# A layer of prefix-scan attention and a three-weight feed-forward: early orders, x rows and one addition moved

## The chip, the cores and the metric

The kernel runs on all 8 cores of one Trainium2 chip. Each core takes one of the 8 batch rows (2048 tokens of 1024 features, f32) and all the weights; the cores exchange nothing. The time is the device time of the slowest core, in us. Engines: TensorE (PE, with its weight loads as PEld), VectorE (DVE), ScalarE (ACT), GpSimd (POOL), SyncE (SP). SP, ACT and POOL also issue DMAs.

## The reference, cut

```
x = x + attn(layernorm(x));  x = x + ffn(layernorm(x))

attn(x): xn = x * rsqrt(mean(x^2) + eps)
         M  = (xn @ W_m.T).reshape(B, T, 256, 2, 2);  M /= max(norm(M), 1e-6)
         S[t] = M[t] @ M[t-1] @ ... @ M[0]              # prefix products of 2x2 matrices
         h  = (S @ v).reshape(B, T, 512)
         return x + out_scale * (h @ W_proj.T)
ffn(x):  return tanh(x @ W1 @ W2 @ W3 + bias)
```

## The kernel before

The 2048 tokens are four quarters q of 512, each of four tiles jt of 128 tokens (n = 4q + jt). Every engine's program is a list of calls written out by hand; an engine works its list strictly in order, and semaphores join the lists. PSUM is four pairs of banks that the TensorE jobs take in turn (`pe_order`, `pair_counts`): a job waits until the job four places earlier has been read out.

**First pass, per quarter.** x is loaded into a slot of `xs` (`load_first`). The moments of a tile come from VectorE (`stats_in`, bn_stats L867/L868), for quarter 3 from ScalarE (`stats_act`, L595 to L599); ScalarE makes the two reciprocal roots with Ln and Exp (`rstd`, L576/L577); VectorE makes the shift -mean*rstd (`stats_out`, L885). Scale and shift give `xn1` (`apply1`: ScalarE L585; tiles 2 and 3 of quarter 0 on VectorE L897). TensorE turns the tile (`turn`, L399), ScalarE copies it to `xnT` (`turned_out`, L605), and TensorE multiplies with the four quarters of w_scan (`scan_in`, m(q, h, ep), L413). ScalarE evicts each product twice, as it is and squared (`m_out`, L617/L621). VectorE adds the squares (`norm_add` L904, `norm_sum` L910), ScalarE makes the inverse root (`inverse`, L627/L628), VectorE multiplies (`norm_mul`, L917) and runs the scan of 2x2 products as a tree on [128, ...] tiles (`up_mul`, `up_add`, `down_mul`, `down_add`, `leaf_mul`, `leaf_add` L1034, all two-input instructions on SBUF). The quarters follow one another on VectorE.

**Weights.** W1 W2 W3 is folded into one matrix while the quarters run: `fold1` (L427, evicted by `fold1_out` L643), `fold2` (L441). The bias is split into three bf16 rows on VectorE (`split_bias`) for a matmul with ones (L471).

**Second pass.** TensorE projects (`proj`, L456), VectorE adds the residual out of PSUM (`residual`, L1061), ScalarE squares (`moments`), GpSimd makes the root with a small multiply-add and a pow (`rstd2`, L351/L354), ScalarE scales (`apply2`), SyncE turns by DMA, TensorE does the feed-forward (`ffn`, L476), ScalarE the tanh into one of four `bt` buffers (L689), VectorE the last addition x + shift + tanh (`last_add`, L1076), SyncE stores.

POOL's queue carries, in the order of `pool_program`: the tiles of x quarter 1, the quarters of w_scan (1 MB read as f32, 0.5 MB written as bf16), w_ffn1t, w_ffn2, w_ffn3, and x of quarters 2 and 3. SyncE's queue carries x of quarter 0, the second reading of x, w_proj, turns and stores. A tile is every second row of a block of 256 rows of x, so each partition of a tile reads one row of 4 KB.

Of the kernel before, what the change touches and what calls it, by code (L numbers as in the profile page):

```python
# [66 lines left out]
def build_nc():  # L67
# [135 lines left out]

# [1135 lines left out]
```

## Time and profile before

| | us |
|---|---|
| median of 2 runs (lowest to highest) | 258.2 (257.42 to 258.97) |
| the profiled execution, its time | 260.14 |
| its span on the slowest core (5) | 258.5 (cores 252.2 to 258.5) |
| busy: PE, DVE, ACT, POOL | 217.9, 200.3, 173.5, 34.3 |

The rows further down are of core 5 in this execution. A timeline row has the start in us, the length, engine, line, instruction, what it writes and reads, and in brackets how long its engine was idle before it and what ended that. Lengths of instructions in a row overlap by about 0.1 us, so the spacing of starts is the better price.

### The profile page before, as it was taken

Reading aid. Unit: us, or ns where it says so; the run is one execution under the profiler, and the core shown is the slowest. Engines: PE = TensorE matmul, PEld = TensorE weight load, DVE = VectorE, ACT = ScalarE, POOL = GpSimd, SP = SyncE. Lnnn points to the kernel's source line nnn. Section 1 sums busy time; section 2 is a strip of 40 time slices with the busy share of each in tenths; the row PEclk is TensorE's granted clock in tenths of the full one; section 3 lists DMA queues with packets and bytes.
Section 4 is the critical chain, followed back from the end, with each engine's and each line's share of the span. In section 5 each row is a group of like instructions: output and inputs, shape, how many; then the busy total and the mean of one; then the engine's idle time right before and its main releaser. Section 6 shows DMA issues by size and latency. Waiting matters only on the chain.

```text
span 258.5 us, 3632 instructions; the slowest of 8 cores (252.2 to 258.5 us)
## 1 busy us (share of the span) xinstructions
PE 217.9 (84%) x1056; PEld 100.5 (39%) x1056; DVE 200.3 (77%) x331; ACT 173.5 (67%) x250; POOL 34.3 (13%) x61
## 2 busy tenths in 40 slices
PE   0023788499999399999999999999999999999892
PEld 0022243234444144454444444444444444443340
DVE  0389705979988799988999998898999889773142
ACT  0264259925669999999957688769668673456821
POOL 2542000200010000000000042133433110021100
PEclk9999999869999979999999999999999999999999
DMA  5999999999873408808738068223976746424464
GB/s 78 249 190 194 162 179 173 172 305 255 247 125 51 74 0 302 190 0 302 113 76 324 3 219 188 43 43 63 342 206 157 209 123 181 155 114 82 127 199 162
DMA packets 30634, 41.19 MB, mean 159 GB/s; under 512 B 22419, under 2 KB 22419, under 8 KB 30230
## 3 DMA queue, kind: packets, MB, share of 16 engines
q1 hardware_dynamic: 26144, 24.13, 33.1%
q0 software_dynamic: 4176, 16.78, 30.6%
q8 instruction: 9, 0.15, 0.2%
q10 hardware_dynamic: 294, 0.05, 0.1%
q14 instruction: 11, 0.09, 0.1%
HBM read 35.70 MB, written 8.39 MB: 171 GB/s over the span
## 4 chain that ended last, share of the span: by engine, by line
PE 67%; DMA 14%; ACT 9%; issue 5%; POOL 2%; DVE 1%; ACTq 0%; DVEq 0%; SPq 0%; POOLq 0%
PE ps L413 20%; PE ps L476 17%; PE ps L441 11%; DMA ws<-w_scan 10%; PE ps L456 9%; PE ps L427 7%; DMA xs<-x 3%; PE ps L471 2%; ACT xn L597 1%; ACT xn L595 1%; DMA xnT<-w 1%; PE ps L399 1%; ACT w L659 1%; DVE xlast L1061 1%; POOL xs L332 1%
## 5 line engine op out<-in xcount | busy, mean ns | idle before, releaser
L413 PE MATMUL ps<-xnT,ws 128*128 128x512 bf16 x256 | 62.6, 403 | 8.7 <-DMA ws<-w_scan 5.6
L476 PE MATMUL ps<-w,xnT 128*128 128x512 bf16 x256 | 57.9, 379 | 2.2 <-DMA xnT<-w 2.2
L413 PEld LDWEIGHTS ps<-xnT,ws 128*128 128x128 bf16 x256 | 25.9, 103 | 42.0 <-issue 16.3
L476 PEld LDWEIGHTS ps<-w,xnT 128*128 128x128 bf16 x256 | 24.9, 98 | 32.9 <-issue 3.1
L399 PE MATMUL ps<-ident_sb,xn 128*128 128x128 bf16 x128 | 11.3, 243 | 24.7 <-ACT xn L585 22.6
L427 PE MATMUL ps<-w,w 128*128 128x512 bf16 x128 | 30.1, 392 | 0.1
L456 PE MATMUL ps<-wpb,hT 128*128 128x512 bf16 x128 | 29.9, 379 | 0.0
L441 PE MATMUL ps<-w,w 128*128 128x512 bf16 x128 | 28.8, 379 | 0.0
L617 ACT ACTIVATE ab<-ps 128x1024 f32<-128x1024 f32 x16 | 16.3, 1022 | 17.5 <-PE ps L413 17.5
L689 ACT ACTIVATE bt<-ps 128x1024 f32<-128x1024 f32 x15 | 15.1, 1011 | 10.8 <-PE ps L476 10.8
L351 POOL TENSOR_SCALAR ve<-ss 128x1 f32<-128x1 f32 x16 | 7.0, 435 | 113.0 <-ACT xn L659 69.6
L917 DVE SCALAR_TENSOR_TENSOR ab<-sq,ab 128x2048 f32<-128x2048 f32 x8 | 18.3, 2288 | 3.7 <-ACT sq L628 3.7
L399 PEld LDWEIGHTS ps<-ident_sb,xn 128*128 128x128 bf16 x128 | 9.2, 108 | 28.3 <-issue 26.4
L427 PEld LDWEIGHTS ps<-w,w 128*128 128x128 bf16 x128 | 12.7, 100 | 15.6 <-issue 2.3
L456 PEld LDWEIGHTS ps<-wpb,hT 128*128 128x128 bf16 x128 | 12.5, 98 | 15.1
L441 PEld LDWEIGHTS ps<-w,w 128*128 128x128 bf16 x128 | 12.5, 98 | 14.9
L605 ACT ACTIVATE xnT<-ps 128x1024 bf16<-128x1024 bf16 x16 | 16.2, 1020 | 2.0 <-PE ps L399 2.0
L585 ACT ACTIVATE xn<-xs,bxn,lnr 128x1024 bf16<-128x1024 f32 x14 | 17.2, 1235 | 0.5 <-DVE bxn L885 0.5
L942 DVE TENSOR_TENSOR tmp<-ab 128x1024 f32<-128x1024 f32 (+7 forms) x30 | 17.3, 577 | 0.0
L904 DVE TENSOR_TENSOR sq<-sq 128x1024 f32<-128x1024 f32 x8 | 9.8, 1224 | 8.5 <-ACT sq L621 8.3
L621 ACT ACTIVATE sq<-ps 128x1024 f32<-128x1024 f32 x16 | 16.3, 1020 | 0.0
L867 DVE BATCH_NORM_STATS2 bn<-xs 128x6 f32<-128x512 f32 x12 | 8.2, 687 | 10.3 <-DMA xs<-x 10.3
(88 smaller groups left out, 307.9 us busy)
## 6 DMA issues: line engine op xcount, KB each, us to landing
w<-w_ffn POOLq DMA_DIRECT2D x8, 512.0 KB, 8.7
xs<-x POOLq DMA_DIRECT2D x2, 2048.0 KB, 30.9
xs<-x SPq DMA_DIRECT2D x2, 2048.0 KB, 8.9
y<-xs SPq DMA_DIRECT2D x8, 512.0 KB, 3.7
xs<-x SPq DMA_DIRECT2D x4, 512.0 KB, 10.0
xs<-x POOLq DMA_DIRECT2D x4, 512.0 KB, 11.7
ws<-w_scan POOLq DMA_DIRECT2D x4, 512.0 KB, 23.1
w<-w_ffn1t POOLq DMA_DIRECT2D x2, 1024.0 KB, 35.2
```

The costliest lines, as they stand in the source:

```text
L399: mm = e.transpose(out[:, 128 * g:128 * (g + 1)], xn1[:, jt, 128 * g:128 * (g + 1)], ident[:, :])
L413: mm = e.matmul(pair("m", q, h, ep)[:, 512 * e2:512 * (e2 + 1)], ws[:, job, e2, g, :], xnT[:, q % 2, g, :], start=(g == 0), stop=(g == 7))
L427: mm = e.matmul(pair("f1", eb)[:, 512 * c:512 * (c + 1)], w2[:, eb, k, :], w1[:, k, 512 * c:512 * (c + 1)], start=(k == 0), stop=(k == 7))
L441: mm = e.matmul(pair("f2", cb)[:, 512 * f:512 * (f + 1)], w12[:, k, 128 * cb:128 * (cb + 1)], w3[:, k, 512 * f:512 * (f + 1)], start=(k == ...
L456: mm = e.matmul(pair("p", q, jt)[:, 512 * c:512 * (c + 1)], hT[:, q % 2, kt, jt // 2, 128 * (jt % 2):128 * (jt % 2 + 1)], wpb[:, kt, 512 * ...
L476: mm = e.matmul(pair("f", q, jt)[:, 512 * c:512 * (c + 1)], xnT[:, q % 2, g, 128 * jt:128 * (jt + 1)], w123[:, g, 512 * c:512 * (c + 1)], ...
L585: e.activation(xn1[:, jt, :], xs[:, SLOT1[q], jt, :], AF.Identity, bias=bxn[:, n:n + 1], scale=lnr[:, 1, n:n + 1]).then_inc(xn_ready if q ...
L605: out = e.activation(xnT[:, q % 2, :, 128 * jt:128 * (jt + 1)], src[:, 1024 * (jt % 2):1024 * (jt % 2 + 1)].rearrange("p (g c) -> p g c", ...
L617: e.activation(ab[:, q % 2, 2 * ep:2 * ep + 2, :, h, :], src[:, :].rearrange("p (e a u) -> p e a u", e=2, a=2), AF.Copy)
L621: e.activation(sq[:, h, 2 * ep:2 * ep + 2, :], src[:, :].rearrange("p (e t) -> p e t", e=2), AF.Square).then_inc(sem_free("m", q, h, ep), 1)
L917: e.scalar_tensor_tensor(m, inv.unsqueeze(1).broadcast_to([128, 4, 2, 256]), 1e6, m, OP.min, OP.mult).then_inc(normed, 1)
L942: return step(e.tensor_tensor(t, late[:, :, 1, :].unsqueeze(2).broadcast_to(shape), early[:, 1, :, :].unsqueeze(1).broadcast_to(shape), OP ...
```

## The change

- x is viewed with pairs of token rows as one row: a DMA of a half or a whole quarter has rows of 8 KB in place of 4 KB. The tiles are numbered accordingly (`column`, `proj`'s slice of hT).
- Quarter 1 of x comes as two halves of 1 MB in place of four tiles; POOL's queue begins w_scan 0, 1, half 0, w_scan 2, half 1, w_scan 3 in place of x, x, x, w_scan 0, x, w_scan 1, 3, 2. All of w_ffn2 stands ahead of x of quarter 3.
- `split_bias` moves on VectorE from between the first statistics to behind `apply1(0, 3)`. The shift of quarter 0's tiles is made on ScalarE (`shift0`, with -mean from VectorE); tiles (1,0), (1,1), (1,3) are scaled on VectorE in place of ScalarE.
- TensorE: `scan_in(0, 1, 1)` behind the turns of tiles (1,2), (1,3); `fold1(0)` and `fold1(1)` one projection later.
- ScalarE: a new order to the middle of the first pass (rows below).
- The last addition of tiles n = 0 to 7 is on GpSimd, as two instructions; `yp_ready` counts them for the store and for tanh's buffer.

```diff
-    x_v = x_d.rearrange("(q jj p par) d -> q p par jj d", q=4, jj=2, p=128, par=2)
+    x_v = x_d.rearrange("(q jj p par) d -> q p jj (par d)", q=4, jj=2, p=128, par=2)
...
 # pool_program
-            for jt in (0, 1, 2):
-                load_first(1, jt)
             load_ws(0)
-            load_first(1, 3)
-            for i in (1, 3, 2):
-                load_ws(i)
+            load_ws(1)
+            load_first(1, 0)
+            load_ws(2)
+            load_first(1, 1)
+            load_ws(3)
             load_w1(0)
             load_w1(1)
             load_w2(0)
             load_first(2)
-            load_w2(1)
+            for i in (1, 2, 3):
+                load_w2(i)
             load_first(3)
...
+            def last_add(q, jt):
+                n = 4 * q + jt
+                wait_read(e, "f", q, jt)
+                e.tensor_scalar(bt[:, n % NBT, :], bt[:, n % NBT, :], br[:, n:n + 1], None,
+                                OP.add).then_inc(shifted, 1)
+                e.wait_ge(shifted, n + 1)
+                e.tensor_tensor(xslot(q, jt), xslot(q, jt), bt[:, n % NBT, :],
+                                OP.add).then_inc(yp_ready, 1)
...
 # scalar_program
+            def shift0(jt):
+                e.wait_ge(lnr_ready, jt + 1)
+                e.activation(bxn[:, jt:jt + 1], negm[:, jt:jt + 1], AF.Copy,
+                             scale=lnr[:, 1, jt:jt + 1]).then_inc(ln_ready, 1)
...
             m_out(1, 1, 0)
-            fold1_out(1)
+            inverse(1, 0)
+            fold1_out(0)
             rstd(2, 0, 4)
+            apply1(2, 0)
             m_out(1, 1, 1)
-            stats_act(3, 0)
+            fold1_out(1)
             inverse(1, 1)
...
 # vector_program
+            for jt in range(4):
+                stats_in(0, jt, jt + 1)
+            apply1(0, 2)
+            apply1(0, 3)
+            for i in range(5):
+                split_bias(i)
+            residual_factors(0)
             stats_in(1, 0, 2)
-            split_bias(4)
             stats_out(1, 0, 2)
-            residual_factors(0)
+            apply1(1, 0)
+            apply1(1, 1)
             stats_in(1, 2, 4)
             norm_add(0, 0)
+            stats_out(1, 2, 4)
             norm_sum(0, 0)
-            stats_out(1, 2, 4)
+            apply1(1, 3)
             residual_factors(1)
...
-            last_add(0, 0)
             residual(1, 2)
             up_mul(3, 1)
             residual(1, 3)
             up_add(3, 1)
-            last_add(0, 1)
             up_mul(3, 2)
```

Three places show how instructions move. ScalarE, first pass, from the eviction of m(1,1,0) on. Here ab and sq are the two evictions of a projection, sq<-sq the inverse, w12<-ps a fold eviction, lnin and lnr the roots of a quarter, xn1 the scaled tile. Before:

```order
L627 ACTIVATE sq<-sq 128x512
L628 ACTIVATE sq<-sq 128x512
L617 ACTIVATE ab<-ps3 128x4x256
L621 ACTIVATE sq<-ps3 128x1024
L643 ACTIVATE w12<-ps0 128x1024
L576 ACTIVATE lnin<-lnin 128x2x4
L577 ACTIVATE lnr<-lnin 128x2x4
L617 ACTIVATE ab<-ps1 128x4x256
L621 ACTIVATE sq<-ps1 128x1024
L595 ACTIVATE xn,sx<-xs 128x1024
```

Now:

```order
L654 ACTIVATE ab<-ps2 128x4x256
L658 ACTIVATE sq<-ps2 128x1024
L664 ACTIVATE sq<-sq 128x512
L665 ACTIVATE sq<-sq 128x512
L680 ACTIVATE w12<-ps3 128x1024
L607 ACTIVATE lnin<-lnin 128x2x4
L608 ACTIVATE lnr<-lnin 128x2x4
L622 ACTIVATE xn1_49<-xs,bxn,lnr 128x1024
L654 ACTIVATE ab<-ps0 128x4x256
L658 ACTIVATE sq<-ps0 128x1024
L680 ACTIVATE w12<-ps1 128x1024
```

The inverse (1,0) now stands behind the eviction of m(1,1,0) and ahead of the first fold eviction, and the scaling of quarter 2's first tile ahead of the eviction of m(1,1,1); the first statistics of quarter 3 (L595) have gone further back.

ScalarE again, where quarter 3 is reached: the last statistics of quarter 3 (four instructions that read or write sx, mv), its roots and the scaling of its first tiles. Before:

```order
L605 ACTIVATE xnT<-ps3 128x8x128
L643 ACTIVATE w12<-ps2 128x1024
L605 ACTIVATE xnT<-ps3 128x8x128
L576 ACTIVATE lnin<-lnin 128x2x4
L577 ACTIVATE lnr<-lnin 128x2x4
L643 ACTIVATE w12<-ps0 128x1024
L643 ACTIVATE w12<-ps1 128x1024
L585 ACTIVATE xn1_49<-xs,bxn,lnr 128x1024 x2
```

Now:

```order
L632 ACTIVATE xn,sx<-xs 128x1024
L633 ACTIVATE mv<-sx 128x1
L634 ACTIVATE xn,ssx<-xs,mv 128x1024
L636 ACTIVATE mv<-ssx 128x1
L607 ACTIVATE lnin<-lnin 128x2x4
L608 ACTIVATE lnr<-lnin 128x2x4
L680 ACTIVATE w12<-ps1 128x1024
L622 ACTIVATE xn1_49<-xs,bxn,lnr 128x1024 x2
```

The fourth statistics, before five instructions further ahead, now stand directly ahead of the roots that need them.

GpSimd, second pass, from the load of the last quarter on (ve and r are the two steps of a root). Before:

```order
L346 DMA xlast<-x 128x4x1024
L351 TENSOR_SCALAR ve<-ss 128x1
L354 TENSOR_TENSOR r<-ve,mhalf 128x1
L351 TENSOR_SCALAR ve<-ss 128x1
L354 TENSOR_TENSOR r<-ve,mhalf 128x1
```

Now:

```order
L361 DMA xlast<-x 128x2x2048
L375 TENSOR_SCALAR bt<-bt,br 128x1024
L378 TENSOR_TENSOR xs<-xs,bt 128x1024
L365 TENSOR_SCALAR ve<-ss 128x1
L368 TENSOR_TENSOR r<-ve,mhalf 128x1
L375 TENSOR_SCALAR bt<-bt,br 128x1024
L378 TENSOR_TENSOR xs<-xs,bt 128x1024
L365 TENSOR_SCALAR ve<-ss 128x1
L368 TENSOR_TENSOR r<-ve,mhalf 128x1
```

Each root now waits behind a last addition of two 1024-wide instructions.

## Rows read from the trace of the kernel before

**Rows 1.** The page, part 4: the chain that ended last, by engine and by line
```profile
PE 67%; DMA 14%; ACT 9%; issue 5%; POOL 2%; DVE 1%; ACTq 0%; DVEq 0%; SPq 0%; POOLq 0%
PE ps L413 20%; PE ps L476 17%; PE ps L441 11%; DMA ws<-w_scan 10%; PE ps L456 9%; PE ps L427 7%; DMA xs<-x 3%; PE ps L471 2%; ACT xn L597 1%; ACT xn L595 1%; DMA xnT<-w 1%; PE ps L399 1%; ACT w L659 1%; DVE xlast L1061 1%; POOL xs L332 1%
```

**Rows 2.** Stretches of 2 us: busy us (instructions) of PE, PEld, DVE, ACT, POOL; PEclk, DMA, GB/s
```profile
16.00:18.00 2.00, 1.01 (x8) 0.78 (x8) 1.74 (x7) 1.58 (x4) 0.00 (x0) 1.00 0.88 156
...
50.00:52.00 2.00, 0.41 (x2) 0.16 (x3) 1.73 (x2) 1.52 (x3) 0.00 (x0) 0.50 0.98 184
...
54.00:56.00 2.00, 2.00 (x6) 0.76 (x5) 1.90 (x2) 0.00 (x0) 0.00 (x0) 0.50 1.03 328
```

**Rows 3.** Timeline to 50 us: start, us, instruction, [idle before <-what ended it]
```profile
27.59 6.16 PE L413 MATMUL ps<-xnT,ws 128*128 128x512 bf16 x16 [4.02 <-DMA ws<-w_scan]
...
30.47 0.69 DVE L867 BATCH_NORM_STATS2 bn<-xs 128x6 f32<-128x512 f32 x1 [1.33 <-DMA xs<-x]
...
34.49 3.61 PE L413 MATMUL ps<-xnT,ws 128*128 128x512 bf16 x16 [0.74 <-DMA ws<-w_scan]
...
39.84 7.07 PE L413 MATMUL ps<-xnT,ws 128*128 128x512 bf16 x32 [0.84 <-DMA ws<-w_scan]
...
40.24 1.23 DVE L904 TENSOR_TENSOR sq<-sq 128x1024 f32<-128x1024 f32 x1 [7.76 <-ACT sq L621]
```

**Rows 4.** Timeline of TensorE, 50 to 130 us
```profile
51.59 9.56 PE L413 MATMUL ps<-xnT,ws 128*128 128x512 bf16 x32 [3.05 <-ACT xnT L605]
...
90.49 0.76 PE L399 MATMUL ps<-ident_sb,xn 128*128 128x128 bf16 x8 [3.95 <-ACT xn L585]
91.40 4.99 PE L427 MATMUL ps<-w,w 128*128 128x512 bf16 x16
...
107.48 0.61 PE L399 MATMUL ps<-ident_sb,xn 128*128 128x128 bf16 x8
```

**Rows 5.** Timeline of VectorE, 50 to 130 us
```profile
53.38 2.29 DVE L917 SCALAR_TENSOR_TENSOR ab<-sq,ab 128x2048 f32<-128x2048 f32 x1 [1.55 <-ACT sq L628]
...
65.64 0.68 DVE L910 SCALAR_TENSOR_TENSOR sq<-sq 128x512 f32<-128x512 f32 x1
...
72.40 0.17 DVE L877 TENSOR_SCALAR lnin<-mv 128x4 f32<-128x4 f32 x1
...
75.34 0.15 DVE L885 SCALAR_TENSOR_TENSOR bxn<-mv,lnr 128x4 f32<-128x4 f32 x1
...
77.11 1.23 DVE L904 TENSOR_TENSOR sq<-sq 128x1024 f32<-128x1024 f32 x1 [0.56 <-ACT sq L621]
...
101.20 0.17 DVE L876 TENSOR_SCALAR lnin<-mv 128x4 f32<-128x4 f32 x1
```

**Rows 6.** Timeline of ScalarE, 50 to 130 us
```profile
75.06 1.02 ACT L617 ACTIVATE ab<-ps 128x1024 f32<-128x1024 f32 x1 [1.89 <-PE ps L413]
...
105.21 2.36 ACT L585 ACTIVATE xn<-xs,bxn,lnr 128x1024 bf16<-128x1024 f32 x2
```

**Rows 7.** Timelines of GpSimd at both ends, and of VectorE from 130 us
```profile
1.11 0.95 POOL L310 MEMSET brow<- 128x1024 f32 x1
...
182.86 2.43 POOL L354 TENSOR_TENSOR r<-ve,mhalf 128x1 f32<-128x1 f32 x1
...
211.07 0.55 POOL L354 TENSOR_TENSOR r<-ve,mhalf 128x1 f32<-128x1 f32 x1
...
182.58 2.29 DVE L942 TENSOR_TENSOR tmp<-ab 128x2048 f32<-128x2048 f32 x1
```

**Rows 8.** Timelines of VectorE and TensorE from 130 us
```profile
177.98 1.28 DVE L1076 SCALAR_TENSOR_TENSOR xs<-xs,br,bt 128x1024 f32<-128x1024 f32 x1 [0.91 <-ACT bt L689]
179.18 1.28 DVE L1061 SCALAR_TENSOR_TENSOR xs<-xs,s,ps 128x1024 f32<-128x1024 f32 x1
...
222.14 1.22 DVE L1034 TENSOR_TENSOR hT<-tmp 128x1024 bf16<-128x1024 f32 x1
...
224.52 5.34 PE L456 MATMUL ps<-wpb,hT 128*128 128x512 bf16 x24
```

More of the change, by code:

```diff
@@ L137, in build_nc @@
         bxn = tile("bxn", [128, 16])
+        negm = tile("negm", [128, 4])
         s1 = tile("s1", [128, 16])
@@ L154, in build_nc @@
         turned = sem("tile_turned")
-        x_in = [[sem(f"x_in{q}_{jt}") for jt in range(4)] for q in range(2)]
+        x_in = [[sem(f"x_in0_{jt}") for jt in range(4)]]
+        x_in += [[half for half in (sem("x_in1_0"), sem("x_in1_1")) for _ in range(2)]]
         x_in += [[sem(f"x_in{q}")] * 4 for q in (2, 3)]
@@ L167, in build_nc @@
         var_ready, lnr_ready, ln_ready = sem("var_ready"), sem("lnr_ready"), sem("ln_ready")
-        xn0_ready = [sem(f"xn0_ready{jt}") for jt in range(4)]
+        xn01_ready = [[sem(f"xn{q}_ready{jt}") for jt in range(4)] for q in range(2)]
         xn_ready = sem("xn_ready")
@@ L198, in sem_free, with added, rows, piece @@
             return free[at[key][0]]
+        def added(n):
+            return (yp_ready, n + 1) if n < 8 else (y_ready, n - 7)
         def xslot(q, jt):
             return (xs[:, SLOT2[q]] if q < 2 else xthird if q == 2 else xlast)[:, jt, :]
+        def rows(d_v, q, jt):
+            return d_v[q, :, jt // 2, D * (jt % 2):D * (jt % 2 + 1)]
+        def piece(t):
+            return t.rearrange("p (jj par) d -> p jj (par d)", jj=2)
+        def column(jt):
+            return 128 * (2 * (jt % 2) + jt // 2)
         def xn2(n):
@@ L378, in pool_program @@
             load_last()
-            for n in range(6, 16):
+            for n in (6, 7, 8, 9):
+                last_add(0, n - 6)
+                rstd2(n)
+            last_add(1, 0)
+            rstd2(10)
+            last_add(1, 1)
+            rstd2(11)
+            last_add(1, 2)
+            last_add(1, 3)
+            for n in range(12, 16):
                 rstd2(n)
@@ L674, in tanh @@
                 if n == 15:
[L676 removed]
+                    e.wait_ge(*added(n - NBT))
                     for c in range(2):
@@ L875, in stats_in @@
                 sl = slice(4 * q + lo, 4 * q + hi)
+                if q == 0:
+                    e.tensor_scalar(negm[:, sl], mv[:, sl, 0], -1.0, None, OP.mult)
                 e.tensor_scalar(lnin[:, 0, sl], mv[:, sl, 1], EPS_LN, None, OP.add)
@@ L893, in residual_factors, with apply1 @@
                                             OP.mult, OP.mult))
-            def apply1(jt):
-                e.wait_ge(ln_ready, jt + 1)
-                e.tensor_scalar(xn1[:, jt, :], xs[:, SLOT1[0], jt, :], lnr[:, 1, jt:jt + 1],
-                                bxn[:, jt:jt + 1], OP.mult, OP.add).then_inc(xn0_ready[jt], 1)
+            def apply1(q, jt):
+                n = 4 * q + jt
+                e.wait_ge(ln_ready, n + 1)
+                if q >= 1:
+                    e.wait_ge(turned, n - 3)
+                e.tensor_scalar(xn1[:, jt, :], xs[:, SLOT1[q], jt, :], lnr[:, 1, n:n + 1],
+                                bxn[:, n:n + 1], OP.mult, OP.add).then_inc(xn01_ready[q][jt], 1)
             def norm_add(q, h):
```

140 lines of the change are left out of this document (55 added, 85 removed), and 4 rows, old and new, of the table order.

## The prediction

> **What bounds the kernel now.** I read three views in this order. The chain of waits first: TensorE is 67% of the path that ended last, DMA 14% (10 of it the quarters of w_scan), ScalarE 9% [rows 1]. So it is TensorE's matmuls, and at two places what they wait for. The timeline then shows the places. Up to 39.84 us TensorE starts each of the first scan projections (L413) on a quarter of w_scan, at 27.59, 34.49 and 39.84 [rows 3]. It then waits 3.05 us for ScalarE's copies before 51.59, and 3.95 for ScalarE's scaling of quarter 2 before 90.49, since ScalarE's order has three statistics of quarter 3 ahead of it [rows 4]. From 91.40 to the projection of the last quarter at 224.52 no idle stands before a TensorE group [rows 4, 8]. VectorE is the other full engine: it is idle until 40.24, where the first norm addition (L904) starts after 7.76 us of waiting; I call this moment A. From A it runs with short waits only (the longest in my rows 1.55 at 53.38) to the last addition of the scan at 222.14, which ends at 223.36, 1.2 us before TensorE uses it [rows 3, 5, 8]. So whatever moves A, or makes VectorE's chain longer, moves the end; TensorE's time saved ahead of that chain is given back.
>
> **The start: −4 us.** The split of the bias, five instructions, leaves the first statistics and stands before the second quarter's; the three-instruction shift of the first tiles goes to ScalarE, and two tiles of quarter 1 are scaled on VectorE. All this lies ahead of A, where VectorE idles 7.76 us [rows 3], and costs nothing; uncovered, the five and two instructions, the widest as long as a 1.2 us addition, would be up to 7 us. What sets A in the change is another thing: the second half of x's quarter 1, now fifth on POOL's queue, whose statistics stand ahead of the first norm addition in VectorE's order. Before it lands, x quarter 0 (2 MB), three quarters of w_scan (1 MB read each) and x quarter 1 (2 MB) have to: 7 MB. Before the change 6 MB had landed at 34.49 and 8 MB at 39.84 [rows 3], so 7 MB by about 37; the statistics of two tiles (four at 0.69 and three small ones) take 3.1 more, and A stays at about 40. That is the bound without gain: 0. The other bound is the rate of x. In 16 to 18 us, when the tiles of 4 KB rows run, 156 GB/s land, in 54 to 56, in a whole quarter of x, 328 [rows 2]: 2.1 MB in 13.4 or 6.4 us, at most 7 us. The halves have rows of 8 KB like the w_scan quarters, of which two landed in 5.35 us (34.49 to 39.84), so I take more than half of it: A at 36.2, −4, with 0 to −7 for the range. The loads of w_ffn1t, w_ffn2 and the later quarters stand behind the same bytes as before and are hidden: nothing of theirs is in the waits of rows 4.
>
> **The middle: +7.3 us.** Here the order of ScalarE decides, counted from A. Before, norm_mul of the second half is at 53.38, A+13.1; the change puts the eviction of the next projection, (1,0,0), ahead of the inverse it needs, and I get A+14.5 (third and fourth tile scaled by A+2.7, turned, projected by A+6.9; ScalarE meanwhile an inverse, an eviction and two copies, to A+7.6; next projection to A+11.1; its eviction 2.0, Ln and Exp 1.4. A projection of 16 matmuls is 3.5, half of the 39.84 row, a copy of 128x1024 on ScalarE 1.0 and a scaling 1.2 [rows 3, 6]). VectorE's order after this is the same as before, so its distances hold: the norm sum at 65.64 and the shift of quarter 2 at 75.34 come 12.3 and 22.0 us later [rows 5], now at A+26.8 and A+36.5. ScalarE now asks for both in its own order earlier: the inverse (1,0) stands before the first fold eviction, and rstd and scaling of quarter 2 before the eviction of projection (1,1,1). It waits for the one, then for the other, about 15 us in sum, with all the later work queued behind: the eviction ends at A+39.8, and the second norm addition, before at 77.11 = A+36.9, starts at A+40.0, +3.1.
> From there ScalarE has 30.15 us of work without a gap before, 75.06 to 105.21 [rows 6]. The same work, with one fold eviction more (1.0) and a wait of 1.4 for the second norm sum, starts now at A+36.75: the scaling of quarter 3 could start at A+69.2. But the fourth statistics of quarter 3, early before, now is almost the last of it, at A+68. VectorE's rstd input of quarter 3, at 101.20 = A+61 before, waits for it, then adds the two halves (2.4 us) and only then writes the shift. So scaling ends, and the turn of quarter 3 on TensorE starts, at A+72.0; before it was 107.48 = A+67.2 [rows 4]: +4.8. TensorE has been out of work since A+63.5. After such a hole the rows show a granted clock of 0.50 (50 to 52 us), 1.2 GHz of 2.4, and 32 matmuls took 9.56 us instead of 7.07 [rows 2 to 4]: +2.5. Bounds: +2, if half of ScalarE's wait is made up and the clock stays up; +9, if it falls twice. The holes up to 91 us are in this sum: they are gone, and the wait for quarter 3 stands in their place.
>
> **The end: +9.6 us.** Eight last additions (1.20 us from start to start [rows 8]) leave VectorE: 9.6 us less. Each becomes two instructions on GpSimd, a tensor_scalar and a tensor_tensor of 128x1024 f32, between the small pow instructions that ScalarE's second scaling waits for. The trace has no such pair. Its nearest row is a memset of that size, 0.95 us, which only writes [rows 7]: 1.9 us a pair is the lower bound; one stream at a time (two, and three) gives 4.75, the upper. I take 3.0: two reads of the second one after the other, 8 pairs, 24 us. The Trainium skill, "GPSIMD Engine Reference", section 3.1, has 4497 ns for a two-input add of 2048 f32, by which my estimate would be 2.25 + 0.95 = 3.2 a pair and 26 us.
> What they do to VectorE is the main question. The trace shows one direction: a pow of 128x1 takes 0.55 us alone, and 2.43 at 182.86, where it ends 0.42 after VectorE's tensor_tensor of 182.58 does [rows 7]. GpSimd gets no read in while VectorE's two-input instruction runs. Bounds: 0, if this is one-sided; all of GpSimd's time, if VectorE is held likewise. I take the second, since a resource that one holds for a whole instruction is nearest to one that either holds. The Trainium skill, "SBUF — State Buffer", section "Who interferes with whom", says the same of a VectorE instruction with two SBUF inputs against a GpSimd one that reads: whoever issues first keeps the shared ports for its whole length. By that rule moving work between these two engines gains nothing; the 2.43 us row agrees for one side, and no row shows the other.
> From 177.98 to 223.36 VectorE works 45.4 us [rows 8]. Without the eight it is 35.8, with 24 us of being held 59.8; half of the six residual additions (1.2 each, one input from PSUM) lie under GpSimd's time, −3.6: 56.2, or 10.8 longer. The cover between the end of the scan and its projection is 1.2 [rows 8]: +9.6. If VectorE isn't held it is ready early and TensorE, full up to 224.52, takes nothing from it: 0. The upper end, at 4.75 a pair, is +23.6. The tail behind 224.52 keeps its instructions and its order.
>
> **Sum.** The profiled execution took 260.1 us (span 258.5): 260.1 − 4 + 7.3 + 9.6 = 273.0. It lies 1.9 above the median of the runs, 258.2; there it is 271.
>
> **Rivals.** (1) VectorE isn't held: 258.2 − 4 + 7.3 = 261.5. For it: no row shows VectorE stretched beside GpSimd; against it: no GpSimd instruction there is long. 258 to 266. (2) The other side: ScalarE's new order keeps TensorE fed. If TensorE runs without a hole from (1,0,0), at A−4+7.6 = 43.8, then 13 groups of 3.5 and four turns of 0.5 bring it to quarter 3's turn at 91, 17 us ahead of 107.48; with VectorE not held and half of these kept, 258.2 − 8.5 to −17, say 247. For it: the hole before 90.49 is ScalarE's, and the statistics that made it move back [rows 4]; against it: the 22.0 us of VectorE's own work before quarter 2's shift. It decides at quarter 2's first turn: at A+35 or before, this rival holds; at A+40, it has fallen. (3) The 8 KB rows bring nothing, the change doing there what it says to no effect: A at 40, 275. That a pow on GpSimd now stands behind a last addition, 3 to 5 us later, and ScalarE's second scaling behind the pow, is no rival by itself: the scaling runs several tiles ahead of its matmul.
>
> **Chances and range.** As forecast 0.42 (264 to 279 us); (3) 0.14; (1) 0.22; (2) 0.22. A measurement of this kernel tells 2%, 5.2 us, from no change: over 263.4 is slower, under 253.0 faster. (2) is faster nearly whole, 0.21; (1) is mostly within 2%, with a little slower: same 0.21; the rest slower, 0.58. The range from 250 to 279 leaves out most of (2) and the top of the POOL bound, 2 in 10.
>
> **What would show it.** The first L904 addition (now L944) on VectorE at 36 us: at 40 the rows bring nothing. ScalarE idle for about 15 us between A+20 and A+37, waiting for VectorE, and TensorE idle about 8 us before the first turn of quarter 3: if not, the middle is wrong. VectorE's 2048-element tensor_tensor instructions next to GpSimd's additions longer than 2.3 us or with gaps before them, and the scan's last addition about 10 us further behind: if not, the end is, and the time is that of rival 1.

## The result, and the profile after

The changed kernel takes 272.27 us (median of nine executions, 271.86 to 286.48) beside 258.13 for the kernel before on the same chips (257.42 to 258.97). The ratio is 1.0549, with a 95% interval of 1.0531 to 1.0566: slower by 14.1 us. Its profiled execution took 271.86 us, span 270.2 on core 2, which is 11.7 more than the profiled one of before. In a few executions of any of these kernels some cores ran at a lower clock, as in the one of 286.48; these are left out of every ratio and comparison below.

The page after, part 1 (busy us, share of the span, instructions), part 4 (the chain that ended last, by engine) and three groups of part 5 (busy us, mean ns, idle time ahead):

```profile
PE 220.9 (82%) x1056; PEld 101.0 (37%) x1056; DVE 213.3 (79%) x326; ACT 170.1 (63%) x251; POOL 79.7 (29%) x75
...
PE 32%; DVE 27%; issue 18%; ACT 16%; DMA 4%; DVEq 1%; ACTq 0%; SPq 0%
...
L375 POOL TENSOR_SCALAR bt<-bt,br 128x1024 f32<-128x1024 f32 x8 | 24.9, 3117 | 0.1
...
L378 POOL TENSOR_TENSOR xs<-xs,bt 128x1024 f32<-128x1024 f32 x8 | 20.8, 2601 | 1.2
...
L703 ACT ACTIVATE nb<-nm,r 128x1 f32<-128x1 f32 x16 | 4.6, 289 | 22.0 <-POOL r L368 22.0
```

The chain was two thirds TensorE [rows 1]; VectorE, 1% before, is now 27% of it. GpSimd, 34.3 us before, is busy 79.7: the sixteen new instructions alone are 24.9 + 20.8 = 45.7 us, so 5.7 us a tile. VectorE has eight long additions less and is busy 13.0 us longer. L703 is where ScalarE waits for the root that GpSimd makes: 22.0 us in sum.

The start and the middle. Timeline of the changed kernel, by engine (start, us, instruction, idle before it and what ended that):

```profile
30.25 0.16 DVE L922 SCALAR_TENSOR_TENSOR bxn<-mv,lnr 128x2 f32<-128x2 f32 x1 [2.94 <-ACT lnr L608]
32.04 0.69 DVE L900 BATCH_NORM_STATS2 bn<-xs 128x6 f32<-128x512 f32 x1
35.21 1.23 DVE L944 TENSOR_TENSOR sq<-sq 128x1024 f32<-128x1024 f32 x1
...
49.93 2.29 DVE L957 SCALAR_TENSOR_TENSOR ab<-sq,ab 128x2048 f32<-128x2048 f32 x1 [2.66 <-ACT sq L665]
...
75.23 1.23 DVE L944 TENSOR_TENSOR sq<-sq 128x1024 f32<-128x1024 f32 x1 [2.26 <-ACT sq L658]
...
103.29 0.17 DVE L911 TENSOR_SCALAR lnin<-mv 128x4 f32<-128x4 f32 x1 [4.44 <-ACT mv L636]
```

```profile
62.84 0.63 ACT L664 ACTIVATE sq<-sq 128x512 f32<-128x512 f32 x1 [7.35 <-DVE sq L950]
...
69.07 0.21 ACT L607 ACTIVATE lnin<-lnin 128x8 f32<-128x8 f32 x1 [3.97 <-DVE lnin L912]
...
72.07 1.24 ACT L622 ACTIVATE xn<-xs,bxn,lnr 128x1024 bf16<-128x1024 f32 x1 [2.48 <-DVE bxn L922]
...
77.36 0.63 ACT L664 ACTIVATE sq<-sq 128x512 f32<-128x512 f32 x1 [1.31 <-DVE sq L950]
```

```profile
75.38 1.01 PE L430 MATMUL ps<-ident_sb,xn 128*128 128x128 bf16 x8 [4.66 <-ACT sq L658]
...
107.40 1.01 PE L430 MATMUL ps<-ident_sb,xn 128*128 128x128 bf16 x8 [8.32 <-ACT xn L622]
108.20 5.51 PE L444 MATMUL ps<-xnT,ws 128*128 128x512 bf16 x16
113.56 0.61 PE L430 MATMUL ps<-ident_sb,xn 128*128 128x128 bf16 x8
```

A, the first norm addition, is at 35.21 (40.24 before, [rows 3]). Ahead of it VectorE waits 2.94 us for ScalarE's roots; for the second half of x (32.04) it does not wait. The second half's norm_mul is at 49.93 = A+14.7. ScalarE idles 7.35 + 3.97 + 2.48 = 13.8 us for VectorE up to A+36.9, and 1.31 more for the second norm sum. The turn of quarter 3 starts at 107.40 = A+72.2, behind a hole of 8.32 us; before it was 107.48 [rows 4]. The sixteen matmuls behind it take 5.51 us for 3.62 further on. Two stretches of 5 us show the clock there, and at the last projections (the number behind POOL's busy time is the granted clock, 0.50 being 1.2 GHz of 2.4):

```profile
105.00:110.00 5.00, 2.60 (x13) 1.52 (x14) 4.87 (x8) 4.03 (x5) 0.00 (x0) 0.50 0.00 0
235.00:240.00 5.00, 4.53 (x15) 1.80 (x16) 5.00 (x4) 0.34 (x1) 3.35 (x2) 0.67 0.27 78
```

At 113.56 TensorE stands 2.2 us behind the kernel before, where this turn was at 111.38, although its A was 5.0 us earlier.

The end. GpSimd, VectorE and TensorE, and a row of TensorE before:

```profile
180.56 2.86 POOL L375 TENSOR_SCALAR bt<-bt,br 128x1024 f32<-128x1024 f32 x1
183.58 2.48 POOL L378 TENSOR_TENSOR xs<-xs,bt 128x1024 f32<-128x1024 f32 x1
```

```profile
180.69 3.15 DVE L980 TENSOR_TENSOR P<-ab 128x2048 f32<-128x2048 f32 x1
183.76 4.44 DVE L982 TENSOR_TENSOR tmp<-ab 128x2048 f32<-128x2048 f32 x1
...
207.75 2.38 DVE L982 TENSOR_TENSOR tmp<-ab 128x64 f32<-128x64 f32 x1
...
229.68 3.37 DVE L1116 SCALAR_TENSOR_TENSOR xthird<-xthird,br,bt 128x1024 f32<-128x1024 f32 x1
...
233.04 2.06 DVE L1074 TENSOR_TENSOR hT<-tmp 128x1024 bf16<-128x1024 f32 x1
```

```profile
171.88 1.89 PE L487 MATMUL ps<-wpb,hT 128*128 128x512 bf16 x8
...
208.60 0.59 PE L502 MATMUL ps<-bias,ones 128*128 128x512 bf16 x2 [1.17 <-ACT bt L726]
...
221.33 3.61 PE L507 MATMUL ps<-w,xnT 128*128 128x512 bf16 x16 [0.48 <-DMA xnT<-w]
...
227.08 3.61 PE L507 MATMUL ps<-w,xnT 128*128 128x512 bf16 x16 [1.71 <-DMA xnT<-w]
235.47 6.74 PE L487 MATMUL ps<-wpb,hT 128*128 128x512 bf16 x24 [4.77 <-DVE hT L1074]
```

```profile
169.70 1.89 PE L456 MATMUL ps<-wpb,hT 128*128 128x512 bf16 x8
```

Beside GpSimd's tensor_scalar (180.56, 2.86 us) VectorE's tensor_tensor of 2048 elements takes 3.15 us, beside its tensor_tensor (183.58) 4.44; alone it took 2.29 [rows 7]. One of 64 elements lasts 2.38 us at 207.75. The scan's last addition ends at 235.10; before it ended at 223.36 [rows 8]. TensorE waits 1.17 + 0.48 + 1.71 us for late tiles and then 4.77 for the scan, and the last projections, at a mean clock of 0.67, take 6.74 us instead of 5.34 [rows 8]. Seven projections of 8 matmuls stand ahead of them in all these kernels; I call the start of the first of the seven the mark (171.88, and 169.70 before). From the mark to the last projections it is 63.6 us, before 54.8: 8.8 more. From there to the end of the span it is 34.7, before 34.0.

### The profile page after: what moved, and what is told of

Its sections match the earlier page's. It is cut to its first block, busy times and chain, and to the rows that moved or that the text cites. A ratio compares the mean times of both kernels' runs of the same rounds, so it can differ in the third digit from the quotient of the medians.

```text
span 270.2 us, 3653 instructions; the slowest of 8 cores (268.4 to 270.2 us)
## 1 busy us (share of the span) xinstructions
PE 220.9 (82%) x1056; PEld 101.0 (37%) x1056; DVE 213.3 (79%) x326; ACT 170.1 (63%) x251; POOL 79.7 (29%) x75
## 4 chain that ended last, share of the span: by engine, by line
PE 32%; DVE 27%; issue 18%; ACT 16%; DMA 4%; DVEq 1%; ACTq 0%; SPq 0%
PE ps L444 12%; PE ps L472 10%; PE ps L487 4%; PE ps L507 4%; DVE tmp L982 4%; ACT xnT L642 3%; DMA xs<-x 3%; DVE S L1051 2%; DVE tmp L1043 2%; DVE bn L900 2%; DVE bn L901 2%; ACT xn L634 2%; ACT xn L622 2%; ACT sq L658 2%; DVE ab L1023 2%
## 5 line engine op out<-in xcount | busy, mean ns | idle before, releaser
L444 PE MATMUL ps<-xnT,ws 128*128 128x512 bf16 x256 | 61.8, 399 | 3.1 <-ACT xnT L642 3.1
L365 POOL TENSOR_SCALAR ve<-ss 128x1 f32<-128x1 f32 x16 | 10.2, 638 | 88.0 <-ACT xn L696 75.2
L487 PE MATMUL ps<-wpb,hT 128*128 128x512 bf16 x128 | 31.3, 392 | 4.8 <-DVE hT L1074 4.8
L458 PE MATMUL ps<-w,w 128*128 128x512 bf16 x128 | 31.1, 402 | 0.0
L472 PE MATMUL ps<-w,w 128*128 128x512 bf16 x128 | 28.8, 379 | 0.0
L375 POOL TENSOR_SCALAR bt<-bt,br 128x1024 f32<-128x1024 f32 x8 | 24.9, 3117 | 0.1
L982 DVE TENSOR_TENSOR tmp<-ab 128x1024 f32<-128x1024 f32 (+7 forms) x30 | 21.6, 719 | 0.0
L378 POOL TENSOR_TENSOR xs<-xs,bt 128x1024 f32<-128x1024 f32 x8 | 20.8, 2601 | 1.2
L487 PEld LDWEIGHTS ps<-wpb,hT 128*128 128x128 bf16 x128 | 12.8, 100 | 21.2 <-issue 7.2
L703 ACT ACTIVATE nb<-nm,r 128x1 f32<-128x1 f32 x16 | 4.6, 289 | 22.0 <-POOL r L368 22.0
L472 PEld LDWEIGHTS ps<-w,w 128*128 128x128 bf16 x128 | 12.5, 98 | 14.9
L345 POOL DMA_DIRECT2D w<-w_ffn x4 | 2.1, 536 | 53.8 <-PE ps L458 53.8
L1051 DVE TENSOR_TENSOR S<-tmp 128x4 f32<-128x4 f32 (+7 forms) x32 | 14.2, 443 | 3.0
```

Of the source, the lines that this page charges most:

```text
L375: e.tensor_scalar(bt[:, n % NBT, :], bt[:, n % NBT, :], br[:, n:n + 1], None, OP.add).then_inc(shifted, 1)
L378: e.tensor_tensor(xslot(q, jt), xslot(q, jt), bt[:, n % NBT, :], OP.add).then_inc(yp_ready, 1)
L444: mm = e.matmul(pair("m", q, h, ep)[:, 512 * e2:512 * (e2 + 1)], ws[:, job, e2, g, :], xnT[:, q % 2, g, :], start=(g == 0), stop=(g == 7))
L458: mm = e.matmul(pair("f1", eb)[:, 512 * c:512 * (c + 1)], w2[:, eb, k, :], w1[:, k, 512 * c:512 * (c + 1)], start=(k == 0), stop=(k == 7))
L472: mm = e.matmul(pair("f2", cb)[:, 512 * f:512 * (f + 1)], w12[:, k, 128 * cb:128 * (cb + 1)], w3[:, k, 512 * f:512 * (f + 1)], start=(k == ...
L487: mm = e.matmul(pair("p", q, jt)[:, 512 * c:512 * (c + 1)], hT[:, q % 2, kt, jt % 2, 128 * (jt // 2):128 * (jt // 2 + 1)], wpb[:, kt, 512 ...
```

## The experiments

**Each part alone: e1 and e2.** e1 undoes the additions on GpSimd, e2 makes that part alone.

```diff
 # e1, in the changed kernel (vector_program; pool_program keeps only rstd2)
             leaf_add(2)
+            last_add(0, 0)
             residual(1, 2)
...
 # e2, in the kernel before: the changed kernel's last_add in pool_program, the same eight lines off VectorE
```

> The changed kernel with one part undone: the eight last additions are on VectorE again, at their places of before; start, ScalarE's order and everything else as changed. Theory (GpSimd's pairs hold VectorE, about 3.0 us for each of eight, and that is the whole loss at the end): 260 to 261 us, since TensorE stood 2.2 us behind the kernel before after the middle (fold2 at 121.80 for 119.63); the scan's last addition ends near 225.5, no VectorE two-input instruction is longer than alone (2048 elements 2.3 us). Rival (the loss lies in the first pass, GpSimd's additions use time that was free): 270 us or more, the scan's end near 235.

> The kernel before with one part of the change alone: the eight last additions are on GpSimd as two instructions each. Theory (they hold VectorE by themselves): 267 to 269 us, 8.8 us more for the scan's end and up to 1.4 for TensorE's lower clock behind the wait; VectorE's 2048-element tensor_tensor beside a pair 3 to 4.5 us. Rival (they cost only because the changed first pass leaves VectorE no slack): 260 us or less.

e1 took 261.99 us, ratio 1.0136 (1.0099 to 1.0172); e2 269.64, ratio 1.0419 (1.0389 to 1.0449). TensorE in e1, and VectorE and TensorE in e2:

```profile
225.32 5.34 PE L478 MATMUL ps<-wpb,hT 128*128 128x512 bf16 x24
```

```profile
180.90 4.44 DVE L965 TENSOR_TENSOR tmp<-ab 128x2048 f32<-128x2048 f32 x1
...
232.56 7.89 PE L479 MATMUL ps<-wpb,hT 128*128 128x512 bf16 x24 [4.59 <-DVE hT L1057]
```

Without the additions on GpSimd the last projections start at 225.32 with no wait; with them alone they start behind 4.59 us of waiting for the scan, in a program whose first pass is that of before. So the parts add up: the additions cost about 4.1%, all the rest together 1.4%. e1 lies 1.0 us above its 260 to 261, e2 0.6 above its 267 to 269.

**ScalarE's order: e3 and e4.** Both have the additions on VectorE and differ from e1 in ScalarE's list alone. e3 has the order of before, fitted to the new order on TensorE; e4 is a list of its own.

```diff
 # e3 against e1, scalar_program from m_out(1, 0, 1)
             m_out(1, 1, 0)
-            inverse(1, 0)
             fold1_out(0)
+            inverse(1, 0)
+            m_out(1, 1, 1)
+            fold1_out(1)
             rstd(2, 0, 4)
-            apply1(2, 0)
-            m_out(1, 1, 1)
-            fold1_out(1)
+            stats_act(3, 0)
             inverse(1, 1)
+            apply1(2, 0)
+            stats_act(3, 1)
+            turned_out(2, 0)
+            stats_act(3, 2)
...
 # e4 against e1, the same place
+            fold1_out(0), m_out(1, 1, 1), inverse(1, 0), fold1_out(1), fold1_out(2),
+            rstd(2, 0, 4), fold1_out(3), apply1(2, 0), stats_act(3, 0), inverse(1, 1), ...
```

> As the first run here (additions on VectorE), and ScalarE's order of before from the eviction of m(1,0,1) to the scaling of quarter 3: three statistics of quarter 3 early, the roots of quarter 2 ahead of its scaling by three calls, m(1,1,0) ahead of the first fold's eviction as TensorE's changed order needs it. Theory (the middle's loss is ScalarE's order, the start's 5 us are real): ScalarE waits less than 15 us between 55 and 78, quarter 3's first turn near 102.4 (35.2 + 67.2), 253 to 254 us. Rival (VectorE's own chain eats the 5 us whatever ScalarE's order is): 258 to 260 us.

> As the first run here, with an order of ScalarE made from the trace: the eviction of m(1,1,1) and three fold evictions stand ahead of what waits for VectorE's roots, the first statistics of quarter 3 right behind the first scaling of quarter 2, the other three between its turns. Theory: the second norm addition of quarter 1 no longer waits (72.9 for 75.23), turn of quarter 2 at 73.4 for 75.38, TensorE's hole before quarter 3's first turn 8.3 us shorter or at a full clock, that turn at 101 to 103: 252 to 254 us. If the middle's loss were not ScalarE's order: 258 to 260 us as in the first run.

e3 took 253.88 us, ratio 0.9822 (0.9798 to 0.9845), faster than the kernel before by 1.8%; e4 254.80, ratio 0.9856 (0.9827 to 0.9884), 0.8 us above its 252 to 254. VectorE and TensorE in e3:

```profile
35.51 1.22 DVE L935 TENSOR_TENSOR sq<-sq 128x1024 f32<-128x1024 f32 x1
```

```profile
77.92 1.01 PE L421 MATMUL ps<-ident_sb,xn 128*128 128x128 bf16 x8 [6.91 <-ACT xn L613]
...
102.03 0.61 PE L421 MATMUL ps<-ident_sb,xn 128*128 128x128 bf16 x8
...
219.07 5.34 PE L478 MATMUL ps<-wpb,hT 128*128 128x512 bf16 x24
```

From e1 to e3 only ScalarE's order changes, and the ratio falls by 3.1%, some 8 us. The turn of quarter 3 comes at 102.03 = A+66.5, A+72.2 in the changed kernel, and with no hole ahead of it. The first turn of quarter 2 comes later than there, at A+42.4 for A+40.2, and the kernel is faster all the same. In e4 that turn is at 72.40 = A+38.3, the earliest of all, and the turn of quarter 3 at 101.50 = A+67.4 (its A is 34.15): no gain over e3. What goes with the time is the turn of quarter 3 (102.03 and 101.50 for 107.40), which in the changed kernel stands behind quarter 3's last statistics.

**Held or late: e5, e6, e9, e10.** A GpSimd instruction can cost in two ways: VectorE's instruction beside it gets longer, or what stands behind it on GpSimd, the root that ScalarE's second scaling needs, comes late. e5 leaves the lateness and reads nothing; it leaves out the last addition of the eight tiles. e6 has one-input instructions alone and leaves out the addition of x there.

```diff
 # e5, last_add in pool_program
-                e.tensor_scalar(bt..., bt..., br..., None, OP.add)
-                e.tensor_tensor(xslot(q, jt), xslot(q, jt), bt..., OP.add).then_inc(yp_ready, 1)
+                # six times:
+                e.memset(xslot(q, jt), 1.0)
 # e6
-                e.tensor_tensor(xslot(q, jt), xslot(q, jt), bt..., OP.add).then_inc(yp_ready, 1)
+                e.tensor_scalar(xslot(q, jt), bt..., br..., None, OP.add).then_inc(yp_ready, 1)
```

> The changed kernel, and GpSimd's pair of instructions for each of the eight tiles replaced by six memsets of 128x1024 into the same rows, 0.95 us each, so about as long as the pair's 5.6 us, at the same place of its queue, with no input read (the last addition of those eight tiles is left out). Theory (VectorE is held by GpSimd's reads of SBUF; GpSimd's own lateness is a second, smaller cost through the root that stands behind it): VectorE's 2048-element instruction beside a memset 2.3 us instead of 4.4, the scan's end some 8 us earlier against the middle than in the changed kernel, TensorE waits only 3 to 4 us for the late scaling: 263 to 266 us. Rival 1 (any GpSimd instruction holds VectorE): 272. Rival 2 (GpSimd's lateness costs nothing, since scaling runs ahead): 260 to 261.

> The changed kernel with the second instruction of each pair, a tensor_tensor of two inputs, replaced by a tensor_scalar of one input (the addition of x is left out for those eight tiles). Theory (the two-input instruction holds VectorE for about 2.15 us, the one-input one, though it lasts 2.86, for about 0.85): the pair stays at 5.6 to 5.9 us, VectorE is held 8 x 1.7 = 13.6 us instead of 24, the scan ends 5 to 9 us earlier against the middle: 265 to 267 us, since GpSimd is as late as before. Rival (any GpSimd instruction that reads holds VectorE for its whole length): 272 or more.

e5 took 274.41 us, ratio 1.0615 (1.0592 to 1.0638), and e6 275.40, ratio 1.0653 (1.0619 to 1.0687): no faster than the changed kernel. GpSimd, VectorE and TensorE in e5:

```profile
181.40 5.25 POOL L376 MEMSET xs<- 128x1024 f32 x5
```

```profile
183.77 2.29 DVE L981 TENSOR_TENSOR tmp<-ab 128x2048 f32<-128x2048 f32 x1
...
231.58 1.28 DVE L1115 SCALAR_TENSOR_TENSOR xthird<-xthird,br,bt 128x1024 f32<-128x1024 f32 x1 [11.63 <-ACT bt L725]
```

```profile
224.87 5.30 PE L506 MATMUL ps<-w,xnT 128*128 128x512 bf16 x15 [2.72 <-DMA xnT<-w]
...
234.73 5.34 PE L486 MATMUL ps<-wpb,hT 128*128 128x512 bf16 x24
```

VectorE is not held: 2.29 us in the midst of memsets. Yet the last projections start at 234.73, 62.0 us behind the mark (172.75), for 63.6 in the changed kernel and 54.8 before. TensorE waits for turned tiles (2.72 us before 224.87; behind it the matmuls take 5.30 us for 3.62, at a mean clock of 0.72 from 224 to 230), and VectorE waits 11.63 us for a tanh before 231.58: the last addition of tile (2,0) stands in its list ahead of the scan's last addition, and is itself queued behind ScalarE's waiting for the roots. My theory, that the lateness is a small second cost, fell. The time is that of rival 1, but its reason, that any GpSimd instruction holds VectorE, fell too.

Two things keep e5 from pricing the change's own lateness. Its GpSimd is slower: the last of the six roots that stand among the memsets ends 46.5 us behind the first memset's start, in the changed kernel 44.2 behind the first addition's. And it loses more behind the last projections: TensorE waits 4.73 us for turned tiles before 250.85, where the sixteen matmuls take 6.31 us, and the end lies 38.6 us behind 234.73, for 34.7 in the changed kernel. In e6, GpSimd and VectorE:

```profile
184.24 5.07 POOL L378 TENSOR_SCALAR xs<-bt,br 128x1024 f32<-128x1024 f32 x1 [0.17 <-POOL bt L375]
```

```profile
184.40 2.28 DVE L982 TENSOR_TENSOR tmp<-ab 128x2048 f32<-128x2048 f32 x1
```

Here the one-input instruction gives way: it takes 5.07 us where VectorE's, started 0.16 us behind it, takes 2.28. The lengths of all of VectorE's instructions, added up (for each group the count times the mean), price both kinds. In e1 they make 217.9 us, of which the eight additions are 10.2, so 207.7 for the rest. After the change they make 228.2: held by 20.5 us, 2.6 a tile. In e6 it is 213.1, in e5 208.1: held by 5.4 and 0.4. So the two-input instruction does most of the holding. e6 has the time of its rival, but not by the rival's reason: its VectorE is held a quarter as long as the change's, and its GpSimd is later, with the root that ends 44.2 us behind the first addition in the changed kernel at 48.9.

e9 then takes GpSimd's lateness away and leaves the holding; e10 takes away both. The roots of tiles 6 to 11 are made on VectorE in both, with 1.5 - 0.5 v in place of the pow, so these tiles are scaled otherwise; e10 leaves out the last addition of the eight tiles as well.

```diff
 # e9, in the changed kernel: roots of tiles 6 to 11 from GpSimd's list to VectorE's
             up_mul(3, 1)
+            rstd2(6)
...
+                e.tensor_scalar(ve[:, n:n + 1], ss[:, n:n + 1], 1.0 / D, EPS_LN, OP.mult, OP.add)
+                e.tensor_scalar(r2[:, n:n + 1], ve[:, n:n + 1], -0.5, 1.5, OP.mult, OP.add)
 # e10: e9, and five memsets in place of each pair
```

> [...] Theory H (holding VectorE is enough by itself): VectorE's chain from 178 still has 24 us of hold in it, the scan's last addition ends near 235, 268 to 272 us. Theory L (GpSimd's lateness, through the pow, is what costs; the hold alone fits beside it): TensorE's waits before the last projections fall away, 261 to 265 us.

> As the run before in this call (roots of tiles 6 to 11 on VectorE, the pow replaced by 1.5 - 0.5 v), and GpSimd's pairs replaced by five memsets of 128x1024 a tile, about 5.3 us (the last addition of eight tiles left out): neither hold nor lateness. Both theories: 260 to 262 us, as in run e1 where the additions were back on VectorE. More than 264 would mean a third cost, such as tanh's buffer that GpSimd still frees.

Beside e9, e10 and e11 the kernel before took about 262 us, so the three are read as ratios and by their traces: e9 277.33 us, 1.0588 (1.0467 to 1.0710); e10 263.84 us, 1.0069 (1.0018 to 1.0119). VectorE and TensorE in e9, and TensorE in e10:

```profile
185.44 4.44 DVE L980 TENSOR_TENSOR tmp<-ab 128x2048 f32<-128x2048 f32 x1
```

```profile
240.83 7.34 PE L485 MATMUL ps<-wpb,hT 128*128 128x512 bf16 x24 [10.39 <-ACT hT L673]
```

```profile
228.96 5.34 PE L484 MATMUL ps<-wpb,hT 128*128 128x512 bf16 x24
```

TensorE in the slowest core of each, in us; "late" and "held" say what the kernel has:

| | the mark | last projections | from the mark | from there to the end |
|---|---|---|---|---|
| before, neither | 169.70 | 224.52 | 54.8 | 34.0 |
| e1, neither | 170.50 | 225.32 | 54.8 | 33.5 |
| e10, neither | 174.14 | 228.96 | 54.8 | 33.3 |
| changed, both | 171.88 | 235.47 | 63.6 | 34.7 |
| e5, late | 172.75 | 234.73 | 62.0 | 38.6 |
| e9, held | 173.56 | 240.83 | 67.3 | 35.2 |

With neither the loss at the end is gone, to a tenth of a microsecond; that e10 is late at the mark comes from ahead of it. Held alone costs as much as the change or more. VectorE makes twelve small root instructions more in e9, which take 2.3 us of the 12.5. ScalarE still waits 2.3 to 4.2 us for each root there, since VectorE, held, makes them late; but TensorE waits only 1.65 us before the scan, and 10.39 for it. The scan's last addition ends at 240.4 and not near 235. So holding is sufficient. Late alone costs 7.2 us up to the last projections and 4.6 behind them in e5, which is later than the change; what lateness costs at the change's own pace no run shows. It is at least the 3.4 us that TensorE waits for late tiles in the changed kernel. So the two costs do not add up: each covers much of the other.

**e11** exchanges leaf_add(3) and last_add(2, 0) on VectorE in the changed kernel.

> The changed kernel with one exchange on VectorE: the scan's last addition ahead of the last addition of tile (2,0), which takes 3.37 us there beside a GpSimd instruction. Theory H (VectorE's chain is the bound at the end): the scan's end and TensorE's last projections 3 us earlier, 269 us. Theory L (TensorE's tiles and GpSimd's lateness bound the end): 272 us, no change.

It took 273.42 us, ratio 1.0451 (1.0361 to 1.0540): the interval holds both expectations. VectorE in e11:

```profile
231.37 2.12 DVE L1068 TENSOR_TENSOR S<-ctmp 128x4 f32<-128x4 f32 x1
```

The exchange put another two-input instruction, of 4 elements, beside GpSimd's tensor_tensor, and it took 2.12 us. The last projections start at 235.05, 61.7 us behind the mark (173.40) for 63.6 in the changed kernel: 1.9 earlier and not 3. The gain does not reach the end. Behind them TensorE waits 2.47 us for a turned tile before 250.30, and from the mark to the end it is 98.3 to 98.6 us on the eight cores, in the changed kernel 98.3 to 99.9. So the scan is not the only bound of the end.

**What sets A: e7, e8, e12.** e7 loads quarter 1 of x by tiles, e8 makes ScalarE's roots earlier in e3, e12 gives the kernel before the new order of the queue.

```diff
 # e7, load_first in pool_program
-                    e.dma_start(out=piece(xs[:, SLOT1[q]])[:, jj[0], :], in_=x_v[q, :, jj[0], :])
+                    for jt in (2 * jj[0], 2 * jj[0] + 1):
+                        e.dma_start(out=xs[:, SLOT1[q], jt, :], in_=rows(x_v, q, jt))
 # e8, scalar_program of e3
-            m_out(0, 0, 0)
             rstd(1, 0, 2)
+            m_out(0, 0, 0)
 # e12, pool_program of the kernel before
+            load_ws(0), load_ws(1), load_first(1, 0), load_first(1, 1),
+            load_ws(2), load_first(1, 2), load_first(1, 3), load_ws(3)
```

> The changed kernel with quarter 1 of x loaded as four tiles of 4 KB rows at the places of the two halves in POOL's queue. Theory of the prediction (the landing of the second half sets A, and the 8 KB rows give 4 us of it): A, the first norm addition, at 38 to 40 us for 35.21, the time 273 to 276. Rival (the trace of the changed kernel has no wait of VectorE for x of quarter 1; A is set by the order of ScalarE, where the roots of quarter 1 stand behind the first eviction): A at 35 to 35.5, 272 us.

> The kernel of run e3 (additions on VectorE, ScalarE's middle as before), and one exchange on ScalarE: the roots of tiles (1,0) and (1,1) ahead of the eviction of m(0,0,0) that now holds them up. Theory (A is set by this wait of 2.9 to 3.2 us on VectorE, no longer by a landing): A at 33 to 33.5 for 35.5, quarter 2's first turn up to 2 us earlier than 77.9, 252 to 253 us. Rival (the second half of x lands only just before VectorE asks for it at 32.0): A as before or less than 1 us earlier, with a wait for the DMA in its place, 253.9.

> The kernel before with one thing of the change's start: POOL's queue begins w_scan 0, w_scan 1, x (1,0), x (1,1), w_scan 2, x (1,2), x (1,3), w_scan 3; the four tiles of x keep 4 KB rows, and every engine's order is that of before. Theory (A was set by the second projection, whose quarter of w_scan landed at 34.49 behind the tiles of x; putting two quarters of w_scan first is the start's gain): A at 35 to 37 us for 40.24, 254 to 257 us. Rival (the gain came from the 8 KB rows or from the work moved between VectorE and ScalarE): A at 39 or later, 258 us.

e7 took 272.71 us, ratio 1.0549 (1.0516 to 1.0582), the changed kernel's; A is 34.02 with the first projection at 21.16 (35.21 with it at 21.61). The size of the DMA's rows brings nothing. e8 took 254.90 us, ratio 0.9869 (0.9840 to 0.9899), no faster than e3. VectorE in e8:

```profile
25.49 0.70 DVE L891 BATCH_NORM_STATS2 bn<-xs 128x6 f32<-128x512 f32 x1 [0.86 <-DMA xs<-x]
...
32.42 0.69 DVE L891 BATCH_NORM_STATS2 bn<-xs 128x6 f32<-128x512 f32 x1 [1.16 <-DMA xs<-x]
...
35.59 1.23 DVE L935 TENSOR_TENSOR sq<-sq 128x1024 f32<-128x1024 f32 x1
```

The wait for the roots, 2.94 us in the changed kernel, falls to 0.70, and in its place VectorE waits for the two halves of x, 0.86 and 1.16 us: A stays. The landing (32.42) and the way through the roots (32.04 in the changed kernel) bring VectorE to the second half within half a microsecond of one another. In e12, VectorE:

```profile
33.38 0.69 DVE L869 BATCH_NORM_STATS2 bn<-xs 128x6 f32<-128x512 f32 x1 [2.70 <-DMA xs<-x]
...
37.04 0.69 DVE L869 BATCH_NORM_STATS2 bn<-xs 128x6 f32<-128x512 f32 x1 [2.38 <-DMA xs<-x]
...
39.02 1.22 DVE L906 TENSOR_TENSOR sq<-sq 128x1024 f32<-128x1024 f32 x1
```

A moves by 1.2 us alone, and e12 takes 258.21 and 258.68 us in two executions, beside 258.11: the time of the rival. The second projection needs no wait for w_scan any more, but the tiles of x land at 33.4 and 37.0, where in e7, with the same order and the same size of rows, the last was there by 32.0. What is left between e7 and e12 on the DMA side is the numbering of the tiles: in the changed kernel two tiles that follow in the queue read neighbouring rows of x, in the kernel before they read rows of two different blocks. That this makes the rest of the gain is by elimination; no run shows it alone.

## Why the prediction came out as it did

The time forecast, 271 us, is 1.3 below the measured median, and slower was the side with the most weight. The forecast change, 12.8 us, lies between that of the medians (14.1) and that of the two profiled executions (11.7), from which the steps below are read. They fared differently.

**The start, −4: −5.0 measured, its reason missed.** Its mechanism, that the landing of x's second half sets A, holds in part: in the changed kernel VectorE waits for ScalarE's roots, and e8, where that wait is short, finds the landing right behind it. The bias split and the shift cost nothing, as forecast: VectorE is through with them before the first half lands (0.86 us of waiting in e8). "The halves have rows of 8 KB like the w_scan quarters, of which two landed in 5.35 us (34.49 to 39.84), so I take more than half of it" is the step that failed: with rows of 4 KB A is no later (e7). Two quarters of w_scan ahead of x bring 1.2 us (e12); the rest goes, by elimination, with the numbering of the tiles. Rival 3, no gain, fell.

**The middle, +7.3: 7.2 measured, confirmed term by term.** A+14.5 came as A+14.7, ScalarE's 15 us as 13.8 and the 1.4 for the second norm sum as 1.31, the second norm addition A+40.0 as A+40.0, the last statistics A+68 as 103.29 = A+68.1, the turn A+72.0 as A+72.2, the hole 8.5 as 8.32. The clock was a little over-sized: +2.5 forecast, 2.3 measured (113.56 − 107.40 = 6.16 for 3.9 in the kernel before). With the start's 5.0 that makes 2.2 us behind where I had 3.3, and the runs are near it: e1's 1.0136 is +3.5 us (2.6 to 4.4), and e3, with ScalarE's old order, gains 8 us over e1.

**The end, +9.6: 8.8 measured at the last projections, with two wrong factors and one missed mechanism.** "I take 3.0" a pair was off: 5.7 us, above the bound of 4.75 that I had called the upper. "All of GpSimd's time" holds VectorE was off the other way: 20.5 of 45.7 us. The forecast's 24 us, less the 3.6 under the residual additions, is 20.4, beside 20.5 measured: the errors cancel, which is luck. The Trainium skill, "SBUF — State Buffer", section "Who interferes with whom", has a two-input VectorE instruction contend with a GpSimd one that reads and not with one that only writes: e5 agrees (2.29 us beside memsets), and e6 shows that it depends on the reader too (5.4 us held for sixteen one-input instructions). The prediction also takes from that section that whoever issues first keeps the shared ports for its whole length. e6's pair did not go so, and the measurement decides: GpSimd's instruction started at 184.24, 0.16 us ahead of VectorE's, and it was the one drawn out. The Trainium skill, "GPSIMD Engine Reference", section 3.1, has 4497 ns for a two-input add of 2048, by which my estimate for the two-input half was 2.25 us. The trace has 2.36 to 2.48 for it where VectorE does not press. It was the one-input half, 2.86 us, that I priced by a memset at 0.95.
The mechanism I put aside was "That a pow on GpSimd now stands behind a last addition, 3 to 5 us later, and ScalarE's second scaling behind the pow, is no rival by itself: the scaling runs several tiles ahead of its matmul". It is one: in e5, where VectorE is not held, the time is 274 us. A tile takes GpSimd 7.2 us (eight from 180.56 to 238.5) where TensorE takes 3.9 to 5.6 for one, so each root is later than the last, and the lead of a few tiles is used up. With that, rival 1 was mispriced: were VectorE not held, the time would not be 261.5. My estimate is 265, from 261.5 and the 3.4 us of TensorE's waits for late tiles, up to the 274 of e5, whose GpSimd is later. Only without both is it 262 (e1).
Not in the sum at all was the clock behind the last wait: 6.74 us for 5.34, +1.4, of which 0.7 is left at the end (34.7 for 34.0).

**Rival 2, TensorE kept fed,** fell on its price: the hole was there. Its point of decision, the first turn of quarter 2, came at A+40.2, where it was to have fallen, but was the wrong one: e3 has that turn at A+42.4 and is the fastest of all, e4 has it at A+38.3.

## What to carry to other kernels

An addition moved to an idle engine has three prices, to be worked out apart: its own time there, what it does to the instructions of the engines beside it, and what stands behind it in that engine's list. Compare the last with the pace of its consumer over the whole series, not with the lead at its start. And when two causes end at the same wait, removing one shows little: take away each alone and both together before either is believed or dismissed.

## What the runs showed that I had not expected

- GpSimd's tensor_scalar of 128x1024 f32 with one input takes 2.86 us, longer than its tensor_tensor with two (2.36 to 2.48), and three times the memset of that size (0.95).
- Holding depends on the kind: 16 one-input instructions held VectorE 5.4 us, 8 pairs of both kinds 20.5, 48 memsets 0.4. It does not shrink with VectorE's instruction: 64 elements took 2.38 us beside a tensor_tensor, and even 4 elements 2.12.
- It goes both ways: GpSimd's tensor_scalar grew from 2.86 to 5.07 us beside a VectorE tensor_tensor that started 0.16 us after it (e6), while the one at 180.56 in the changed kernel kept its 2.86 us and VectorE's, 0.13 us behind it, took 3.15.
